# Where four blocks of a matrix are loaded and turned in a graph attention kernel

### What is the reference?

```python
XW = X @ W
s_col = XW @ a[0, :f]; s_row = XW @ a[0, f:]
den = exp(leaky_relu(s_row[:, None] + s_col[None, :], 0.01))
num = A @ den
att = where(num != 0, den / where(num != 0, num, 1.0), 0.0)
out = x + A @ (att @ XW)
```

### What does the change do?

Row block 12 is loaded behind the first twelve, into `row_bc`, once the scores are out of it, and turned after block 11. Block 13 is loaded behind the first piece of the store of half 0, into `table`, after the product `XW` in it has been stored; that store moves from the SyncE queue, late, to the ScalarE queue, early. Blocks 14 and 15 are loaded after the first matmul of slot 0, into `reg_sq` and `row_bc`, and turned after slots 4 and 5. All four are loaded in whole rows of 8 KB. The line of row scores (`s_line`) and the carry rows of half 1 get other buffers, `pick_row` moves into a gather buffer, the exponentials come after block 11 and not 9, the broadcast of the row scores waits for all blocks to be turned, the carries of half 1 move from slots 3 to 10 to slots 7 to 14, and the pieces of half 1 are stored from slot 8 on, one in two slots, where it was from slot 4 on, one in three. The filler matmuls (`keep_warm`) become half as wide; the two groups behind block 11 (7 and 8 of them) become one of 12.

```diff
@@ -53,7 +53,7 @@
 
     COUNTS_AFTER = {3: (0,), 4: (1,), 5: (2,), 6: (3,), 7: (4, 5), 8: (6,), 9: (7, 8), 10: (9, 10),
                     11: (11, 12, 13, 14, 15)}
-    EXPS_AFTER = 9
+    EXPS_AFTER = 11
     RING = 4
     H = N // 2
     HC = C // 2
@@ -71,10 +71,10 @@
     FAR = 1e4
     WSORT = 3
 
-    H1_TURN = {0: T - 2, 1: T - 1}
+    H1_TURN = {4: T - 2, 5: T - 1}
     ROW_EXP_AT = 13
-    H1_CARRIES = {3 + k: (2 * k, 2 * k + 1) for k in range(T // 2)}
-    H1_CARRIES_AT = 11
+    H1_CARRIES = {7 + k: (2 * k, 2 * k + 1) for k in range(T // 2)}
+    H1_CARRIES_AT = 15
 
     def last_slot(e):
         return e // T * S + T + e % T
@@ -134,7 +134,8 @@
         pick_node = reg_sq[:, 0:T * S].bitcast(BF16).rearrange("p (t n) -> p t n", n=2 * S)
         pick_s = reg_sq[:, T * S:T * S + WSORT * T * S // 2].bitcast(BF16).rearrange(
             "p (t k n) -> p t k n", k=WSORT, n=S)
-        pick_row = row_bc[:, N // 4:3 * N // 4].bitcast(BF16).rearrange("p (t r) -> p t r", r=P)
+        late_rows = [row_bc[:, :], table.rearrange("p t f -> p (t f)")[:, 0:N], reg_sq[:, :], row_bc[:, :]]
+        pick_row = half_slots[HALF_RING - 1].bitcast(BF16).rearrange("p (t r) -> p t r", r=P)
         w_bc = reg_w
         h_t = reg_sq
         compared = [v[:, k * H:(k + 1) * H].bitcast(BF16) for v in (reg_w, reg_sq) for k in range(2)]
@@ -204,7 +205,7 @@
         hi = temp(T)
         wide = temp(S, T)
         w_line = reg_n[0:T, N - P:N]
-        s_line = row_bc[0:T, 0:P]
+        s_line = den_now[0:T, 3, :]
         in_step = den_now[:, 0:2, :].rearrange("p a b -> p (a b)").bitcast(BF16).rearrange("p (a b) -> p a b", b=S)
         skipped = temp(S)
         slot_s = temp(S)
@@ -222,7 +223,7 @@
         rstd = row_bc[:, 9 * T:10 * T]
         minus_mean = row_bc[:, 10 * T:11 * T]
         PAD = T // 2
-        carry_sb = [den_now[:, 6:8, :].rearrange("p a b -> p (a b)"), reg_sq[:, 0:Q]]
+        carry_sb = [den_now[:, 6:8, :].rearrange("p a b -> p (a b)"), table.rearrange("p t f -> p (t f)")[:, T * FA - Q:T * FA]]
         att_sum = row_bc[:, :].rearrange("p (t f) -> p t f", f=P)
         x_again = ring[:, 0, 0:N].rearrange("p (t f) -> p t f", f=P)
         result = ring[:, 2, 0:N].rearrange("p (t f) -> p t f", f=P)
@@ -273,11 +274,12 @@
                 elif r < T - RING:
                     sp.dma_start(ring[:, r % RING, 0:N], rows).then_inc(ld_adj[r % RING], 16)
                 else:
-                    sp.dma_start(big[:, :, r * P:(r + 1) * P], rows.rearrange("p (t k) -> p t k", k=P)).then_inc(
-                        ld_late[r % RING], 16)
+                    sp.dma_start(late_rows[r % RING], rows).then_inc(ld_late[r % RING], 16)
 
             for r in range(T - RING):
                 load_row(r)
+            sp.wait_ge(nat_ok, 2)
+            load_row(T - 4)
 
             def store_piece(h, k):
                 t = k * PIECE_T
@@ -287,9 +289,9 @@
             sp.wait_ge(adj_sb, T // 2 * C)
             for k in range(PIECES):
                 store_piece(0, k)
-            for r in range(T - RING, T):
-                load_row(r)
-
+                if k == 0:
+                    sp.wait_ge(xw_stored, 16)
+                    load_row(T - 3)
             sp.wait_ge(s_line_ok, 1)
             sp.dma_start(s_line_dram.rearrange("o (t p) -> (o t) p", p=P), s_line).then_inc(s_stored, 16)
 
@@ -298,14 +300,16 @@
             sp.wait_ge(w_stored, 16)
             sp.wait_ge(node_done, 1)
             sp.dma_start(w_bc[:, N // 2:N], w_line_dram[:, N // 2:N].broadcast_to((P, N // 2))).then_inc(w_loaded, 16)
-            sp.wait_ge(xw_sb, XW_BANKS)
-            sp.dma_start(xw_dram.rearrange("(t p) f -> p t f", p=P), table[:, :, 0:FO]).then_inc(xw_stored, 16)
+            sp.wait_ge(num_done, 1)
+            for r in range(T - 2, T):
+                load_row(r)
             sp.wait_ge(s_stored, 16)
+            sp.wait_ge(adj_turned, T * C)
             sp.dma_start(row_bc[:, :], s_line_dram.broadcast_to((P, N))).then_inc(row_loaded, 16)
 
             sp.wait_ge(adj_sb, T * C)
             for k in range(PIECES):
-                sp.wait_ge(num_done, (3 * k + 4) * HC)
+                sp.wait_ge(num_done, (2 * k + 8) * HC)
                 store_piece(1, k)
 
             def reload(h, t):
@@ -388,6 +392,8 @@
                 else:
 
                     pool.wait_ge(adj_turned, (T - 2 * RING + k // 2 + 1) * C)
+                if g == HALF_RING - 1:
+                    pool.wait_ge(pick_s_done, 1)
                 if g == S:
                     pool.wait_ge(carry_stored[1], 16)
                     pool.wait_ge(adj_t_stored[1], 16 * PIECES)
@@ -403,6 +409,7 @@
                 gather(g)
                 if g == XW_AT:
                     pool.wait_ge(xw_stored, 16)
+                    pool.wait_ge(adj_turned, (T - 2) * C)
                     pool.wait_ge(node_sorted_ok, 1)
                 if g >= XW_AT and g % 2 == 0 and g < XW_AT + 2 * T:
                     gather_xw((g - XW_AT) // 2)
@@ -428,7 +435,7 @@
                     elif r < T - RING:
                         tile = ring[:, r % RING, t * P:(t + 1) * P]
                     else:
-                        tile = big[:, t, r * P:(r + 1) * P]
+                        tile = late_rows[r % RING][:, t * P:(t + 1) * P]
                     last = nc.tensor.transpose(ps[:, C + g, k * P:(k + 1) * P], tile, ident[:])
                 last.then_inc(adj_turned, 1)
 
@@ -439,7 +446,7 @@
             def keep_warm(bank, n):
 
                 for _ in range(n):
-                    nc.tensor.matmul(ps[:, bank, :], zeros[:, 0:P], zeros[:], start=True, stop=True)
+                    nc.tensor.matmul(ps[:, bank, 0:2 * P], zeros[:, 0:P], zeros[:, 0:2 * P], start=True, stop=True)
 
             def keep_warm_tiled(n):
 
@@ -451,7 +458,7 @@
                                              start=True, stop=True)
 
             pe.wait_ge(zeros_ok, 2)
-            keep_warm(3, 4)
+            keep_warm(3, 8)
             keep_warm_tiled(8)
 
             pe.wait_ge(consts, 1)
@@ -459,7 +466,7 @@
             pe.wait_ge(ld_a, 16)
             nc.tensor.transpose(ps[:, 0, 0:P], w_aug[:, 0:FO], ident[:])
             nc.tensor.transpose(ps[:, 1, 0:2], a_in, ident[0:2, 0:2]).then_inc(w_turned, 1)
-            keep_warm(3, 7)
+            keep_warm(3, 14)
             turn_adj(0)
             pe.wait_ge(w_turned_sb, 2)
             nc.tensor.matmul(ps[:, 3, 0:2], w_t, a_t[:], start=True, stop=True).then_inc(wa_done, 1)
@@ -536,10 +543,11 @@
                     count_later(t)
 
 
-            keep_warm(2, 7)
+            turn_adj(T - 4)
+            pe.wait_ge(shift_ok, 2)
             pe.wait_ge(bound_in_ok, 1)
             nc.tensor.matmul(ps[:, 1, 0:T], ones[:], bound_in, start=True, stop=True).then_inc(bound_done, 1)
-            keep_warm(2, 8)
+            keep_warm(2, 12)
 
             pe.wait_ge(shorts_ok, 2)
             pe.wait_ge(member_ok, 1)
@@ -584,7 +592,6 @@
             pe.wait_ge(sorted_ok, 1)
             spread(w_sorted, 0, 2, w_bc_done)
             nc.tensor.transpose(ps[0:T, 1, P:2 * P], w_sorted[:], ident[:]).then_inc(w_line_turned, 1)
-            turn_adj(T - 4)
             pe.wait_ge(carry_sb_ok, 1)
             pe.wait_ge(pick_s_ok, 1)
             for t in range(T):
@@ -701,6 +708,7 @@
                 nc.scalar.copy(h_t[:, g * CH:(g + 1) * CH], ps[:, g, :]).then_inc(act_h_sb, 1)
             copy_turned(0)
             act.wait_ge(xw_sb, XW_BANKS)
+            act.dma_start(xw_dram.rearrange("(t p) f -> p t f", p=P), table[:, :, 0:FO]).then_inc(xw_stored, 16)
             copy_turned(1)
             act.wait_ge(tri_ok, 9)
             act.wait_ge(wa_done, 1)
@@ -728,7 +736,7 @@
                 nc.scalar.activation(row_bc[:], row_bc[:], ACT.Exp, scale=STEEP,
                                      bias=shift[:, 1:2]).then_inc(row_exp_ok, 1)
 
-            for r in range(4, T - RING):
+            for r in range(4, T - 3):
                 copy_turned(r)
                 if r == EXPS_AFTER:
                     exponentials()
@@ -758,6 +766,8 @@
                 if g >= HALF_RING:
 
                     act.wait_ge(num_done, (g - HALF_RING + 1) * HC)
+                if g == 3:
+                    act.wait_ge(s_stored, 16)
                 if g == HALF_RING - 2:
                     act.wait_ge(carry_stored[0], 16)
                 if g == G:
@@ -786,7 +796,6 @@
                 nc.scalar.activation(sq, sq, ACT.Exp, scale=-1.0).then_inc(recip_ok, 1)
 
             copy_w(0, 2)
-            copy_turned(T - 4)
             act.wait_ge(slot_s_ok, 1)
             nc.scalar.activation(slot_gp[:], slot_s, ACT.Exp, bias=shift[:, 1:2]).then_inc(slot_exp_ok, 1)
             nc.scalar.activation(slot_np[:], slot_s, ACT.Exp, scale=SLOPE).then_inc(slot_exp_ok, 1)
@@ -795,9 +804,9 @@
             for g in range(2):
                 den(g)
             copy_w(1, 2)
+            copy_turned(T - 3)
             for g in range(2, G):
                 den(g)
```

(4 more changed lines are left out.)

### What does the profiler show before the change?

One profiled execution on the slowest core, in us unless ns is written; L12 is line 12 of the kernel. 1 busy time (PEld: TensorE's weight loads), 2 busy tenths in 40 slices (PEclk: granted clock), 3 DMA queues, 4 the chain that ended last, 5 costly groups with the idle time before them and its releaser, 6 DMA issues.

```text
span 323.8 us, 6184 instructions
## 1 busy us (share of the span) xinstructions
PE 306.2 (95%) x2235; PEld 223.2 (69%) x2237; DVE 219.3 (68%) x326; ACT 185.4 (57%) x286; POOL 104.7 (32%) x111
## 2 busy tenths in 40 slices
PE   8999978773999998999999999999999999999996
PEld 4899965571633432566666666467777779999996
DVE  5779989950353469999999983799999887010101
ACT  1639987253621166999999951179999776000000
POOL 2010012237246567855888633435400000000000
PEclk9999999996999999999999999999999999999999
DMA  8999899999999757439989985100343366430112
GB/s 252 409 408 420 331 400 404 310 303 378 393 413 367 256 198 271 165 118 358 318 305 321 371 275 184 35 10 17 120 133 130 128 186 211 142 120 0 34 35 64
DMA packets 29611, 75.22 MB, mean 232 GB/s; under 512 B 6506, under 2 KB 13068, under 8 KB 28428
## 3 DMA queue, kind: packets, MB, share of 16 engines
q1 hardware_dynamic: 19588, 56.19, 47.7%
q0 software_dynamic: 9728, 18.37, 16.5%
q10 hardware_dynamic: 264, 0.26, 0.2%
HBM read 71.89 MB, written 19.15 MB: 281 GB/s over the span
## 4 chain that ended last, share of the span: by engine, by line
PE 87%; DMA 5%; DVE 4%; ACT 2%; issue 1%; DVEq 0%; POOLq 0%; ACTq 0%
PE ps L618 33%; PE ps L650 18%; PE ps L630 18%; PE ps L432 6%; PE ps L561 5%; DMA ring<-adj_t,slot_idx 2%; DMA adj_t<-den_now 2%; PE ps L449 2%; DVE big L1025 2%; ACT big L690 1%; PE ps L503 1%; PE ps L496 1%; PE ps L442 1%; PE ps L520 1%; PE ps L476 1%
## 5 line engine op out<-in xcount | busy, mean ns | idle before, releaser
L618 PE MATMUL ps<-ring,den_now 128*128 128x512 f32 x256 | 121.4, 606 | 8.1 <-DMA ring<-adj_t,slot_idx 6.2
L1025 DVE SCALAR_TENSOR_TENSOR big<-big,goes_on,ps 128x1024 f32 x64 | 81.7, 1277 | 45.1 <-PE ps L618 44.6
L394 POOL DMA_INDIRECT ring<-adj_t,slot_idx x64 | 76.6, 1197 | 71.1 <-PE ps L618 44.6
L618 PEld LDWEIGHTS ps<-ring,den_now 128*128 128x128 f32 x256 | 44.9, 192 | 55.4 <-issue 52.7
L630 PEld LDWEIGHTS ps<-table,big 128*128 128x128 f32 x512 | 61.7, 192 | 12.9 <-issue 12.7
L630 PE MATMUL ps<-table,big 128*128 128x128 f32 x512 | 62.2, 275 | 0.0
L650 PEld LDWEIGHTS ps<-row_bc,big 128*128 128x128 f32 x512 | 59.3, 192 | 2.9 <-issue 2.9
L650 PE MATMUL ps<-row_bc,big 128*128 128x128 f32 x512 | 60.6, 275 | 0.0
L768 ACT ACTIVATE den_now<-reg_w,slot_np,slot_gp 128x128 f32 x64 | 30.5, 487 | 27.9 <-PE ps L618 21.9
L782 ACT ACTIVATE reg_sq<-big 128x1024 f32<-128x1024 f32 x32 | 33.5, 1048 | 17.2 <-DVE big L1025 12.2
L1036 DVE SCALAR_TENSOR_TENSOR reg_n<-row_bc,w_inv,big 128x1024 f32<-128x1024 f32 x32 | 41.0, 1283 | 1.6
(11 more groups left out here) (185 smaller groups left out, 171.2 us busy)
## 6 DMA issues: line engine op xcount, KB each, us to landing
adj_t<-big SPq DMA_DIRECT2D x16, 1024.0 KB, 11.7
big<-adj_t SPq DMA_DIRECT2D x32, 512.0 KB, 4.8
big<-in_adj SPq DMA_DIRECT2D x12, 1024.0 KB, 13.7
ring<-in_adj SPq DMA_DIRECT2D x4, 1024.0 KB, 19.3
reg_w<-in_x SPq DMA_DIRECT2D x2, 512.0 KB, 4.6
ring<-adj_t,slot_idx POOLq DMA_INDIRECT x64, 5.5
xw_dram<-table SPq DMA_DIRECT2D x1, 1024.0 KB, 14.9
row_bc<-s_line_dram SPq DMA_DIRECT2D x1, 1024.0 KB, 17.7
```

The source lines that it names most:

```text
L394: nc.gpsimd.indirect_dma_start(out=half_slots[k], out_offset=None, in_=adj_t[h], in_offset=bass.IndirectOffsetOnAxis(ap=slot_idx[:, s:s + ...
L618: nc.tensor.matmul(ps[:, b + c, :], den_now[:, k, :], half_slots[k][:, c * CH:(c + 1) * CH], start=True, stop=True).then_inc(num_done, 1)
L1025: V.scalar_tensor_tensor(out=part, in0=part, scalar=goes_on[:, s:s + 1], in1=ps[:, b:b + HC, :].rearrange("p b n -> p (b n)"), op0=ALU.mul ...
```

### What were the times without the change?

| | |
|---|---|
| time, median of 3 (lowest to highest) | 325.36 us (324.57 to 325.79) |
| the profiled execution | 325.61 us |
| its span | 323.8 us |
| TensorE matmul busy | 306.2 us (95%) |
| VectorE / ScalarE / GpSimd busy | 219.3 / 185.4 / 104.7 us |
| chain that ended last, by engine | TensorE 87%, DMA 5%, VectorE 4%, ScalarE 2% |
| HBM read / written | 71.89 MB / 19.15 MB |

### What did the forecast say?

The prediction took DMA to bound the kernel ahead of slot 0 and TensorE behind it. Its terms, 8.4 + 1.5 - 1 = 9 us, gave 316.4 us, between 311 and 321 (faster 0.90, within 0.5% 0.05, slower 0.05).

### Did it help?

The edit hardly moved the run time (+0.24%).

The changed kernel takes 325.96 us (325.08 to 326.6, 16 runs) where the kernel before takes 325.12 us (323.9 to 325.88, 16 runs): a ratio of 1.0024, 95% interval 1.0013 to 1.0036. So the change makes the kernel 0.2% slower, a small difference but clear of the noise; 316.4 us were forecast. Of the two profiled executions, the one after took 325.46 us with a span of 323.6 us, the one before 325.61 us and 323.8 us.

A forecast was written before the change was run, and what follows sets the result against it.

The forecast's parts named there:

- the sum of 9 us: Whole kernel: 8.4 us earlier at slot 0, plus 1.5 us of clock, minus 1 us waiting for late blocks.
- slot 0 8.4 us earlier: Start of slot 0: near 69.3 us instead of 77.75, once carry rows, first gather and factor come earlier.
- The step that failed: Ahead of the first gather: stores of half 0 drain near 62 us, carry rows near 63.
- the slot indices: Small steps ahead of the first gather: ready at 64.16 us before; moving the exponentials brings the chain forward about 1.5 us.
- the first factor: Ahead of slot 0: binds after the gather; 70.55 us before, through near 69 with the turn of block 13.
- the first gather: Ahead of slot 0: starts near 64 us and, without short packets beside it, lands in 4 to 5 us.
- Carry rows free once short packets are gone: Ahead of the first gather: carry rows land near 63 us, with blocks 14 and 15 gone and long rows used.
- The clock, 1.5 us back: TensorE in slots 0 to 5, granted 0.83: a shorter idle gap returns 1 to 2 us, summed as 1.5.
- Blocks 14 and 15, 1 us of waiting: Slots 4 and 5: loading these blocks beside the gathers makes TensorE wait, allowed for with 1 us.
- The work behind is the same, so the gain reaches the end: Behind slot 0: TensorE has the same work and almost no gaps, so the gain reaches the end.

### Why was the prediction wrong?

The forecast was 316.4 us; the sum of 9 us was slot 0 8.4 us earlier, plus 1.5 us of clock, minus 1 us for the late blocks. Measured: slot 0 0.94 us earlier (76.81 for 77.75), and nothing left at the end.

**The step that failed** is the time at which the pieces of half 0 and the carry rows land. The pieces were to be stored near 62 us and the carry rows near 63, because blocks 14 and 15 no longer share the engines with them. The last piece landed at 70.9 and the carry rows at 71.0. The steps around it held: the slot indices (62.2) and the first factor (68.6) kept to the forecast, and the first gather was issued 1 us behind the carry rows and took 4.7 us, where 4 to 5 were forecast. So these 8 us at the landing account for the 7.5 us missing at slot 0 (76.8 for 69.3).

**The main cause.** The change puts a wait and three transfers of 1 MB ahead of what the first gather waits for, and blocks 14 and 15 had hardly stood in its way. This has three parts.

First, the wait. The XW store, on the ScalarE queue, took 27.9 us to land, and the SyncE queue waited 9.0 us for it, with seven of the eight pieces of the store behind that wait; DMA moved 153 GB/s from 44 to 50 us where it had moved 399. With the XW store moved to the SyncE queue the wait was 2.6 us, slot 0 came 2.3 us earlier and the time was 323.92 us; with the wait put behind the pieces instead, the carry rows landed 3.6 us earlier (67.5), slot 0 came 2.5 us earlier (the gather took 1.1 us longer) and the time was 324.07 us, in place of 325.96. The forecast counted the XW store as 1 MB more, and not as something that others wait for.

Second, the volume. In the kernel before the last piece landed at 60.7 us, with blocks 12 to 15 and the XW store all behind it. Three transfers of 1.05 MB ahead of it or among the pieces, at the 410 GB/s that DMA moved in the changed kernel from 61 to 69 us, are 7.7 us (an estimate). With the XW store on the SyncE queue, and so with all three ahead of it and a wait of only 2.6 us, the last piece landed at 68.0. The forecast had it near 62 without a sum. With the wait behind the pieces the last piece landed at 63.4 and the carry rows at 67.5; with the load of block 12 left out besides, the first gather was issued 3.1 us earlier, slot 0 came 3.9 us earlier and the time fell by another 3.0 us, to 321.03 us.

Third, what was taken out. In the kernel before with blocks 14 and 15 alone moved behind slot 0, the carry rows landed at 68.4 and not 68.8. Block 14 was issued at 60.5 us in the kernel before, less than a microsecond ahead of the carry rows, and block 15 at 65.3. Taking them out shortened the first gather (7.89 us to 5.00), as forecast, but hardly brought the carry rows forward. By 69 us 25.3 MB had been moved after, and 25.1 MB before.

**Carry rows free once short packets are gone.** Wrong: they landed 11.87 us after their issue, where it had been 7.55. In the four traces whose chain runs through them they landed 0.1 to 0.9 us behind the last load or piece that was issued well ahead of them on the SyncE queue, though they go out on the ScalarE queue: at 68.8 before (block 13 at 68.7), at 71.0 after (the last piece at 70.9), at 67.5 with the wait behind the pieces (block 13 at 66.6, while the last piece was there at 63.4), and at 68.4 with blocks 14 and 15 alone moved (block 13 at 68.0). So, as far as these traces show, it is not the last piece alone that counts, but all that is issued ahead of the carry rows.

**The clock, 1.5 us back.** This term failed too: nothing came back. Since the first factor and the turns came earlier and slot 0 did not, TensorE was idle for 5.5 us ahead of slot 0, as against 6.2. Before, slot 0 and the turn behind it took 5.8 us, where they take 3.5 at full clock (1.72 and 1.75): 2.3 us lost. After, the first 20 matmuls took 11.08 us, where they take 8.6 at full clock: 2.5 us lost. (The stretch from 78 to 90 us, from which the term was taken, holds slots 0 to 3 of the kernel before and not 0 to 5; slot 4 began at 91.4.) With a filler that kept the clock at 1.00 the 20 matmuls took 9.02 us, so 2.1 us were to be had there, but that filler held slot 0 up until 79.76 and the time stayed at 326.15 us. The Trainium skill, "TensorE: Matmul & The Clock Gate", section "HAM oscillation — how this bites in real kernels", says that waits for DMA between bursts of matmuls let the engine's clock fall to its lower level. The trace agrees: with TensorE idle from 71.6 to 77.8 us the granted clock was 0.50, that is 1.2 GHz, at 76 to 80 us before; after, with it idle from 71.3 to 76.8, it was 0.50 at 74 to 80. The changed kernel also had an earlier fall that the one before had not: with TensorE idle from 61.8 to 64.3 us the granted clock was 0.50 at 64 to 69, and the turn of block 13 took 3.0 us and not 1.9, and ended at 71.3, where it was to be through near 69. It cost nothing there, as slot 0 waited for its gather and not for TensorE.

**Blocks 14 and 15, 1 us of waiting.** At slot 0 = 76.8 they cost nothing: both arrived as TensorE came to them. But this term depended on slot 0 being late. With slot 0 at 70.47 TensorE waited 2.9 us for block 14, and block 15 took 14.3 us to land: the way from slot 0 to slot 6 grew from 16.6 to 18.4 us, though the slots ran at full clock. With slot 0 at 69.3, these 18.4 us, and the 191.7 and 40.3 us that the changed kernel takes from there to the last run of products and to the end, the time comes to some 319.7 us (an estimate): even then the forecast end would not have been reached.

**The work behind is the same, so the gain reaches the end.** Right in kind: from slot 6 to the last run of products all seven kernels that turn the last two blocks behind slots 4 and 5 took 191.6 to 191.8 us, whatever came before. But with the order of before it was 191.0: slot 6 began at 97.27 there, with three groups of carry matmuls of 1.0 us each done that come later in the new order, and so at 94.27 without them, and the last run at 285.29. The new order costs 0.7 us behind slot 6, and that takes up most of the 0.94 us gained at slot 0. The traces show where: the changed kernel is 0.78 us ahead at slot 19 (126.05 for 126.82) and 0.16 us at slot 26 (147.43 for 147.58), and stays so to the end. Which of the moved steps costs it wasn't tried.

**Slower by 0.8 us in the medians.** The two profiled executions differ by 0.15 us the other way. The spans of the changed kernel's runs went from 323.1 to 324.7 us; what makes that difference, and so the 0.8 us, stays open.

**What the parts of the change are worth.** Moving blocks 14 and 15 behind slot 0 in the kernel before, and nothing else but what that needs, took 335.76 us: in runs of 512 bytes they landed 19 us after their issue, and TensorE waited 9.5 us for block 14. The change as a whole, with long rows and an early XW store, has none of that waiting; which of the two removes how much wasn't tried apart.

### What carries over to other kernels?

A wait put into the queue that issues the big transfers is paid by all of them: ask when the transfer waited for lands beside that traffic, not when it was issued, or put the wait behind what doesn't need it. Where a step waits for a small store, count the bytes of all that is issued ahead of it, on any queue; taking out loads that are issued later gains little, and less than nothing if others are put ahead. And a load that is moved out of a busy stretch has to land somewhere: it makes a new earliest time for the step that uses it.

### What was not expected of the hardware?

The XW store, 1 MB in rows of 512 bytes, took 27.9 us on the ScalarE queue beside the loads of the SyncE queue, while DMA moved 404 to 415 GB/s in all up to 44 us, of which it had about 38 GB/s (1.05 MB in 27.9 us). The Trainium skill, "DMA: Bandwidth & Descriptors", section "Queues, rings and completion order", says that each DMA engine takes turns between the queues it has work for, packet by packet. That would fit a queue of small packets getting few bytes beside one of large packets; no run here shows the turns themselves. With that store in line on the SyncE queue it landed 22.8 us after its issue, and the wait for it ended 4.4 us earlier, at 41.5 and not at 45.9; but DMA moved 300 GB/s from 38 to 44 us, where it had moved 401.

A load of 1 MB beside the gathers took 8 to 14 us to land in rows of 8 KB, and 19 to 20 us in runs of 512 bytes.
